# Pair attention: products of four steps an instruction, gram matrices of two chunks in a row

### Which function is being tuned?

```python
p = x[:, ROW, :]
q = x[:, COL, :]                     # ROW, COL: triu_indices(40, k=1), 780 pairs
inner = p * q
h = jax.nn.relu(jnp.einsum('bpe,he->bph', inner, W1) + b1)   # 64 -> 64
logits = jnp.einsum('bph,oh->bpo', h, W2) + b2               # 64 -> 1
attn = jax.nn.softmax(logits, axis=1)
pooled = jnp.sum(inner * attn, axis=1)
return pooled @ Wl.T + bl
```

### What was edited?

The kernel's constants and the order of three kinds of work change. Products: steps 0 to 3 are computed singly, steps 4 to 31 in pairs as before, and from step 32 on four steps an instruction, with the counts of the semaphore that TensorE waits on worked out to match. Gram matrices: chunks n and n + 1 (n even) are computed one behind the other after step 8n + 5, where each chunk n had its own place after step 8n - 5 (after steps 1 and 3 for the first two). Buffers: `xt` has four instead of three, `x_scaled` four instead of one; scaling chunk n waits for the gram matrix of chunk n - 4, not n - 1. The first chunk is scaled after the products of step 3, not step 1. ScalarE makes a small copy ahead of the loop, before it starts the load of W2.

```diff
...
     BLOCK = 32
     BLOCKS = CHUNK_DUOS * FIELDS // BLOCK
+    SINGLE_STEPS = 4
+    PAIR_STEPS = 32
+
     RING = 4
     INNER_RING = 16
-    XT_RING = 3
+    XT_RING = 4
+    SCALED_RING = 4
     SLOTS = 3
     FIRST_DUOS = 4
     FIRST_BLOCKS = FIRST_DUOS * FIELDS // BLOCK
...
         x_rows = [sb(f"x_rows{s}", [P, CHUNK_DUOS * FIELDS]) for s in range(2)]
         xt = [sb(f"xt{s}", [P, CHUNK_DUOS * EXT]) for s in range(XT_RING)]
         inner = sb("inner", [P, INNER_RING * STEP])
-        x_scaled = sb("x_scaled", [P, CHUNK_DUOS * FIELDS])
+        x_scaled = [sb(f"x_scaled{s}", [P, CHUNK_DUOS * FIELDS]) for s in range(SCALED_RING)]
         gram_rows = [sb(f"gram_rows{s}", [P, 2, GRAM_PAIRS, FIELDS]) for s in range(2)]
         gram = sb("gram", [P, STEP_DUOS * SPAN * FIELDS])
         hidden = [sb(f"hidden{s}", [P, STEP]) for s in range(RING)]
...
         inverse = sb("inverse", [TILE, STEP_DUOS * ROUNDS])
         ratio = sb("ratio", [TILE, STEP_DUOS * ROUNDS])
         y_out = sb("y_out", [ROUNDS, P])
+        table_call = sb("table_call", [P, 1])
...
         gram_dram = nc.dram_tensor("gram_dram", (ROUNDS, STEP_DUOS, 2, 2, ROUND_STEPS, SPAN, FIELDS), F32,
                                    kind="Internal").ap()
+        group_at = {s: 1 for s in range(SINGLE_STEPS)}
+        group_at.update({s: 2 for s in range(SINGLE_STEPS, PAIR_STEPS, 2)})
+        group_at.update({s: 4 for s in range(PAIR_STEPS, STEPS, 4)})
+
+
+        inner_counts = {}
+        made = 0
+        for first, steps in group_at.items():
+            extra = 1 if steps > 1 or first % 2 == 0 else 0
+            for s in range(first, first + steps):
+                inner_counts[s, 0] = made + 1 + extra
+                inner_counts[s, 1] = made + 2 + extra
+            made += 2 + extra
+
         def inner_to(s, half):
-
-
-            return 2 + half + (2 * s if s < 2 else 3 * (s // 2) + 2)
+            return inner_counts[s, half]
         TURN_AT = -6
         SPREAD_AT = -2
-        GRAM_AT = -5
-
-        gram_after = {max(n * CHUNK_STEPS + GRAM_AT, 1 + n): n for n in range(CHUNKS)}
+        GRAM_AT = -3
+
+        grams_after = {(n + 1) * CHUNK_STEPS + GRAM_AT: (n, n + 1) for n in range(0, CHUNKS, 2)}
         turn_after = {n * CHUNK_STEPS + TURN_AT: n for n in range(1, CHUNKS)}
         spread_after = {n * CHUNK_STEPS + SPREAD_AT: n for n in range(1, CHUNKS)}
...
         for s in range(STEPS):
             place["layer", s, 0] = len(place)
             place["layer", s, 1] = len(place)
-            if s in gram_after:
-                place["gram", gram_after[s]] = len(place)
+            for n in grams_after.get(s, ()):
+                place["gram", n] = len(place)
         def count_to(*what):
...
                             at = ab * BANK + m * FIELDS
                             last = nc.tensor.matmul(
                                 banks_of("gram", n)[j * TILE:j * TILE + FIELDS, at:at + FIELDS],
-                                x_scaled[rows, duo * FIELDS:(duo + 1) * FIELDS],
+                                x_scaled[n % SCALED_RING][rows, duo * FIELDS:(duo + 1) * FIELDS],
                                 xt[n % XT_RING][rows, duo * EXT:duo * EXT + FIELDS], start=True, stop=True,
                                 tile_position=(ab * TILE, j * TILE))
                 last.then_inc(slots_filled, 1)
...
                 first_layer(s, 1)
                 if s and not (s > ROUND_STEPS and s % ROUND_STEPS == 1):
                     score(s - 1)
-                if s in gram_after:
-                    gram_matrix(gram_after[s])
+                for n in grams_after.get(s, ()):
+                    gram_matrix(n)
             score(STEPS - 1)
             pe.wait_ge(sums_done, SUMS * ROUNDS)
...
                 to, of = rows_of(0, 1, part, FIRST_BLOCKS, BLOCKS)
                 act.dma_start(to, of).then_inc(x_loaded[0], 16)
             act.wait_ge(zeroed, 1)
+            nc.scalar.copy(table_call[:, :], w2_window[:, 0:1])
             for half in range(2):
                 act.dma_start(w2_window[half * HIDDEN:(half + 1) * HIDDEN, QUAD - 1:QUAD],
                               w2.rearrange("o h -> h o")).then_inc(w2_loaded, 16)
...
             for s in range(STEPS):
                 relu(s, 0)
                 relu(s, 1)
-                if s in gram_after:
-                    copy_gram(gram_after[s])
+                for n in grams_after.get(s, ()):
+                    copy_gram(n)
                 for j in range(STEP_DUOS):
                     r, after = (s - EXP_AT[j]) // ROUND_STEPS, (s - EXP_AT[j]) % ROUND_STEPS
                     if r > 0 and after == 0:
...
             def scale_rows(n):
                 if n == 0:
                     dve.wait_ge(wl_loaded, 2 * 16)
-                else:
-
-                    dve.wait_ge(slots_filled, count_to("gram", n - 1))
+                if n >= SCALED_RING:
+                    dve.wait_ge(slots_filled, count_to("gram", n - SCALED_RING))
                 whole = xt[n % XT_RING][:, :].rearrange("p (d f) -> p d f", f=EXT)
-                nc.vector.tensor_scalar(x_scaled[:, :].rearrange("p (d f) -> p d f", f=FIELDS), whole[:, :, 0:FIELDS],
+                nc.vector.tensor_scalar(x_scaled[n % SCALED_RING][:, :].rearrange("p (d f) -> p d f", f=FIELDS), whole[:, :, 0:FIELDS],
                                         wl_col[:, 0:1], None, ALU.mult).then_inc(scaled_ready, 1)
-            def shift_20(to, at, fields):
-                duos = 2 * STEP_DUOS
+            def shift_20(to, at, duos, fields):
                 nc.vector.tensor_tensor(
                     window_view(inner, to + SHIFTS * SPAN, [[PAIRS, duos], [HALF, 2], [1, LAST]]),
                     window_view(fields, at, [[EXT, duos], [SPAN + LAST, 2], [1, LAST]]),
...
                     window_view(fields, at + half * SPAN + 1, [[EXT, duos], [1, SHIFTS], [1, SPAN]]),
                     ALU.mult).then_inc(inner_ready, 1)
-            def first_products(s):
+            def products(s, steps):
+
+                n, in_chunk = s // CHUNK_STEPS, s % CHUNK_STEPS
                 if s == 0:
                     dve.wait_ge(xt_ready, 1)
-                for half in range(2):
-                    shifts_to_19(s * STEP, s * STEP_DUOS * EXT, STEP_DUOS, xt[0], half)
-                    if s == 0 and half == 0:
-                        shift_20(0, 0, xt[0])
-
-            def products(s):
-
-                n, in_chunk = s // CHUNK_STEPS, s % CHUNK_STEPS
-                if in_chunk == 0 or s == FIRST_DUOS // STEP_DUOS:
+                elif in_chunk == 0 or s == FIRST_DUOS // STEP_DUOS:
                     dve.wait_ge(xt_ready, n + 2)
                 if s >= INNER_RING:
-                    dve.wait_ge(slots_filled, count_to("layer", s + 1 - INNER_RING, 1))
+                    dve.wait_ge(slots_filled, count_to("layer", s + steps - 1 - INNER_RING, 1))
                 to = (s % INNER_RING) * STEP
                 at = in_chunk * STEP_DUOS * EXT
                 for half in range(2):
-                    shifts_to_19(to, at, 2 * STEP_DUOS, xt[n % XT_RING], half)
-                    if half == 0:
-                        shift_20(to, at, xt[n % XT_RING])
+                    shifts_to_19(to, at, steps * STEP_DUOS, xt[n % XT_RING], half)
+                    if half == 0 and (steps > 1 or s % 2 == 0):
+
+                        shift_20(to, at, max(steps, 2) * STEP_DUOS, xt[n % XT_RING])
             def softmax_of_round(r):
                 dve.wait_ge(steps_scored, (r + 1) * ROUND_STEPS)
...
             nc.vector.transpose(w1_turned[:, :], w1_rows[:, :]).then_inc(w1_ready, 1)
             extend(0, 0, FIRST_DUOS)
             for s in range(STEPS):
-                if s < 2:
-                    first_products(s)
-                elif s % 2 == 0:
-                    products(s)
+                if s in group_at:
+                    products(s, group_at[s])
                 if s == 0:
                     turn(0, FIRST_BLOCKS, BLOCKS)
                 if s == 1:
                     extend(0, FIRST_DUOS, CHUNK_DUOS)
+                if s == 3:
                     scale_rows(0)
                 if s in turn_after:
                     turn(turn_after[s], 0, BLOCKS)
```

### Where does the old version spend its time?

How to read it: one execution, slowest core, us unless ns; L and a number is a source line. 1 busy time by engine, 2 the same in 40 slices (tenths; PEclk the granted TensorE clock), 3 DMA queues, 4 the chain that set the end, 5 groups by cost and what they waited for, 6 DMA issues and landing times.

```text
span 1094.1 us, 62756 instructions
## 1 busy us (share of the span) xinstructions
PE 1075.6 (98%) x28700; PEld 529.2 (48%) x28700; DVE 1053.5 (96%) x1234; ACT 938.2 (86%) x1154; POOL 0.7 (0%) x6
## 2 busy tenths in 40 slices
PE   6999999999999999999999999999999999999996
PEld 3455444454446444544444444444554464444442
DVE  8999999999999999999999999999999999999992
ACT  4888888888888888888898888888888888888985
POOL 0000000000000000000000000000000000000000
PEclk9999999999999999999999999999999999999998
DMA  3231322313213222232222223122231321322110
GB/s 60 42 63 32 61 43 36 70 31 67 40 29 71 37 60 41 31 65 43 58 38 56 44 39 70 29 59 45 33 71 30 67 43 29 67 43 56 28 19 32
DMA packets 304565, 51.29 MB, mean 47 GB/s; under 512 B 300208, under 2 KB 300208, under 8 KB 304304
## 3 DMA queue, kind: packets, MB, share of 16 engines
q1 hardware_dynamic: 302832, 47.12, 24.6%
q10 hardware_dynamic: 1472, 0.16, 0.1%
HBM read 34.11 MB, written 13.12 MB: 43 GB/s over the span
## 4 chain that ended last, share of the span: by engine, by line
PE 97%; DVE 2%; SPq 0%; DMA 0%; ACT 0%; issue 0%; DVEq 0%; ACTq 0%
PE slot L303 62%; PE logit_bank L323 30%; PE slot L286 4%; DVE inner L465 1%; DMA x_rows<-in_r_x 0%; ACT hidden L376 0%; SPq L240 0%; DVE weighted L530 0%; DVE xt L436 0%; SPq L242 0%; DVE row_max L516 0%; DVE x_scaled L453 0%; PE slot L353 0%; SPq L245 0%; DVE inner L458 0%
## 5 line engine op out<-in xcount | busy, mean ns | idle before, releaser
L376 ACT ACTIVATE hidden<-slot,b_col 128x780 f32<-128x780 f32 x1024 | 876.2, 910 | 117.3 <-PE slot L303 116.5
L465 DVE TENSOR_TENSOR inner<-xt 128x1520 f32<-128x1520 f32 (+1 forms) x514 | 877.5, 1726 | 1.1
L303 PE MATMUL slot<-inner,w_turned 64*32 64x390 f32 x16384 | 788.1, 489 | 2.5 <-DVE inner L465 2.3
L303 PEld LDWEIGHTS slot<-inner,w_turned 64*32 64x32 f32 x16384 | 319.7, 107 | 331.1 <-issue 281.6
L323 PE MATMUL logit_bank<-hidden,w_window 64*32 64x390 f32 x8192 | 448.6, 487 | 0.6 <-ACT hidden L376 0.6
L323 PEld LDWEIGHTS logit_bank<-hidden,w_window 64*32 64x32 f32 x8192 | 160.8, 105 | 176.3 <-issue 80.1
L286 PEld LDWEIGHTS slot<-xt,x_scaled 64*40 64x40 f32 x4096 | 45.8, 118 | 45.5 <-issue 40.0
L368 ACT COPY gram_rows<-slot 128x640 f32<-128x640 f32 x64 | 44.4, 694 | 22.0 <-PE slot L286 22.0
L458 DVE TENSOR_TENSOR inner<-xt 128x80 f32<-128x80 f32 x256 | 60.0, 235 | 0.0
L286 PE MATMUL slot<-xt,x_scaled 64*40 64x40 f32 x4096 | 53.4, 206 | 4.8 <-DVE x_scaled L453 4.8
L436 DVE STREAM_TRANSPOSE xt<-x_rows 128x640 f32<-128x640 f32 (+1 forms) x65 | 53.9, 829 | 4.3 <-DMA x_rows<-in_r_x 4.3
(11 more groups left out here) (32 smaller groups left out, 26.8 us busy)
## 6 DMA issues: line engine op xcount, KB each, us to landing
x_rows<-in_r_x SPq DMA_DIRECT2D x252, 80.0 KB, 2.5
gram<-gram_dram SPq DMA_DIRECT2D x32, 400.0 KB, 3.8
gram_dram<-gram_rows SPq DMA_DIRECT2D x512, 12.5 KB
gram_dram<-gram_rows SPq DMA_DIRECT2D x256, 25.0 KB
x_rows<-in_r_x ACTq DMA_DIRECT2D x2, 60.0 KB, 2.4
x_rows<-in_r_x SPq DMA_DIRECT2D x2, 60.0 KB, 3.3
x_rows<-in_r_x SPq DMA_DIRECT2D x4, 20.0 KB, 2.0
w_rows<-in_L_rec_W ACTq DMA_DIRECT2D x4, 8.0 KB, 2.2
```

The source lines that it names most:

```text
L303: last = nc.tensor.matmul(banks[to:to + QUAD, ab * BANK:ab * BANK + HALF], w1_turned[rows, part * QUAD:(part + 1) * QUAD], inner[rows, at: ...
L376: nc.scalar.activation(hidden[s % RING][:, half * PAIRS:(half + 1) * PAIRS].rearrange("p (a n) -> p a n", a=2), banks_of("layer", s, half) ...
L465: nc.vector.tensor_tensor(window_view(inner, to + half * HALF, [[PAIRS, duos], [SPAN, SHIFTS], [1, SPAN]]), window_view(fields, at + half ...
```

### How long did it take before?

| what | before |
|---|---|
| time, median of 3 runs | 1096.86 us (1096.61 to 1097.03) |
| profiled execution: time, span | 1095.9 us, 1094.1 us |
| busy: TensorE, VectorE, ScalarE | 98%, 96%, 86% |
| chain that ended last: TensorE, VectorE | 97%, 2% |
| one product on VectorE: 760 elements, 1520 elements | 0.936 us, 1.732 us |
| a gram matrix's copy on ScalarE, a ReLU | 0.694 us, 0.910 us |
| mean granted clock of TensorE | 0.995 |

### What did the forecast say?

TensorE was taken to bound the kernel from about 23 us on. 1096.86 less 4.5 for paired gram matrices and 1.0 for the start gave about 1091.4 us, range 1087.5 to 1094.8.

### Did it help?

Slower: a run takes 1.4% more time than it did.

The changed kernel takes 1113.06 us (1112.17 to 1114.53, 4 runs) against 1096.94 us beside it: ratio 1.0145, 95% interval 1.0132 to 1.0157. The forecast was 1091.4 us, faster.

A forecast was written before the change was run, and what follows sets the result against it.

The forecast's parts named there:

- The second of two gram matrices skips TensorE's emptying, 4.5 us in all.: In each of 32 pairs, the second gram matrix skips 0.15 us of TensorE emptying before a tile-shape change; 4.5 us saved.
- late logits: TensorE waits some 0.1 to 0.2 us for logits in most rounds, ending at 1098 us; slower overall had chance 0.06.
- The start gains about 5 us, nearly all given back at the first round's logits; net 1 us.: TensorE about 5 us further by step 8, waits at step 34 for VectorE's logits copy; net 0 to 1.4 us.
- The slow restart: After the step 34 wait for logits, TensorE may restart slowly, as at 22.66 us; no size given.
- the gram matrix put off: Of the about 2.3 us gained by the first logits wait, 0.9 us is gram work merely postponed.
- Products of four steps buy lead and no time.: VectorE runs some seven steps ahead of TensorE, so work saved by four-step products gives lead and no time.
- Loads of rows behind the later stores take VectorE's lead.: Odd chunks' rows, loaded behind a later gram store, take VectorE's lead each round; with TensorE emptying twice, ends at 1098 us.
- The tail.: The last pair of gram matrices, after step 501, should still reach memory and return before the last sums.

### Why was the prediction wrong?

**The main cause.** Two gram matrices in a row are 256 TensorE instructions (a weight load and a matmul, 128 times) in 1.41 us, and TensorE's instructions come from memory in blocks of 256: 228 packets of 16,384 bytes for 58,505 recorded instructions. In the median the load of a block began 0.95 us after TensorE had entered the block before it; the packet took 0.9 to 1.5 us, and where TensorE stopped, it went on 1.2 to 1.7 us after the packet's end. When a block is used up sooner, TensorE stops at the first instruction of the next one: 26 of 226 blocks began with a weight load that came over 0.45 us after the one before, even between two matmuls of one gram matrix. In 25 of them the block before had been used up in 1.4 to 3.3 us; one came far from any pair, behind a packet that began 3.8 us late, for a reason that the trace doesn't show. A period of 16 steps with a pair took 33.85 us in the mean and 33.04 at its shortest, 0.81 us lost in the mean of 28. With the gram matrices apart and all else as changed the kernel took 1095.5 us instead of 1113.1; with the two in a row but half as many matmuls of double width (half of the gram products left out) it took 1082.5 us and no block began with a stop. With the gram matrices apart as in the kernel before, but each matmul cut in two, it took 1188.1 us, and 45 of 258 blocks began with a stop.

A single gram matrix stays just clear of this: 128 instructions take 0.76 us and the other 128 of a block some 2.6 us at the pace of an ordinary step (96 matmul instructions in 1.97 us). The kernel before used up no block in under 2.79 us and had no stop. That is no sharp limit: in the changed kernel, too, some blocks used up in 2.3 to 3.3 us were followed by no stop.

The Trainium skill, page "Runtime: NRT & Kernel Launch", section "Instruction fetch mechanics", says that instructions are refilled in 16 KiB blocks of 256 through the engine's own DMA queue while the current block runs; the trace agrees, with 228 packets of 16,384 bytes. The same section of the Trainium skill says that this fetch is hidden because instructions are issued more slowly than blocks arrive. The measurement differs and decides: it is hidden at an ordinary step's pace, and not at 256 instructions in 1.41 us.

**"The second of two gram matrices skips TensorE's emptying, 4.5 us in all."** The saving is there and the term was too small: an undisturbed pair saves 0.26 us against two single ones, where 0.15 was forecast. The two matrices take 1.41 us together, not twice 0.76, which is the 0.11 that the forecast didn't have. Had no pair stopped, that would have been some 32 x 0.26 = 8.3 us. This is the gain that the stops overran. The step that failed is the one that took the second matrix to cost its matmuls and nothing more: the sum had no term for the supply of instructions, though 128 matmuls with their loads in 1.41 us are the densest stretch of the program. In its place the runs showed stops of 0.81 us a pair in the mean, about 26 us for 32 pairs, and the way forecast to a slower kernel (late logits) was another one.

**"The start gains about 5 us, nearly all given back at the first round's logits; net 1 us."** Right in kind. TensorE began step 8 at 27.93 us instead of 32.68. It then reached early the score that has to wait until VectorE has copied the first round's logits, waited, and went on 2.31 us ahead of the kernel before; 2.3 was forecast. The slow restart, which the forecast named, cost 1.7 us at a granted clock of 0.64 between 84.3 and 89.0 us. With the gram matrix put off, nothing was left of the gain. With the gram matrices apart the whole rest of the change is worth 0.7 us.

**"Products of four steps buy lead and no time."** Right: with products of two steps and the pairs kept the kernel took 1111.7 us, ratio to the kernel before 1.0144 against 1.0145. In the changed kernel VectorE had 24 us less work and waited 45.9 us for scores instead of 12.0.

**"Loads of rows behind the later stores take VectorE's lead."** This was the forecast's strongest way to no gain, by TensorE waiting for the logits in most rounds, and the kernel is slower, but not for that reason. VectorE was early and waited for the scores in 14 of 15 rounds, all but the first, and with the gram matrices apart, the loads of odd chunks still behind a store, there was no loss.

**The tail.** The last pair's matrices were to reach memory and return before the last sums. Their load was issued at 1088.57 us and such a load lands 3.8 us later; the last sums began at 1102.27 us, behind the exponential. Nothing waited for it.

Open: what fills the 1.2 to 1.7 us between the end of the packet and TensorE's next instruction, and whether a load could be started earlier. No run tried either.

### What carries over to other kernels?

When matmuls of one kind are gathered, count the instructions, not only the columns: where TensorE stopped here, the next block of 256 instructions mostly came 2.1 to 3.9 us after the present one was entered, and a stretch that uses up a block in less than that can stop the engine. Short matmuls are then better spread among long ones, or made wider and fewer. An idle TensorE with "issue" as its releaser in the middle of a group that has a single semaphore is the sign; the longest such wait of the first layer's weight loads (1.6 against 0.4 us) told it before any experiment, while the busy share stayed at 98%.

### What did the runs show of the hardware that was not expected?

At 20 and 40 columns the time of these matmuls follows their number, not their columns: 128 matmuls of 40 columns took 1.41 us and 128 of 20 columns 1.48 us, 11.0 and 11.6 ns each with the weight load. At 80 columns the columns count: 64 matmuls took 1.25 us, 19.5 ns each. Halving 40 columns gained nothing; halving the number at twice the width gained 0.16 us.

After a wait of 2.04 us behind a long full stretch the granted clock fell to its lower level, 1.2 GHz: 0.64 in the mean from 84.3 to 89.0 us in the kernel after. The kernel before had 0.54 from 22.7 to 26.0 us behind its wait of 4.83 us. The two stops at blocks' beginnings between 500 and 567 us brought no such fall in the kernel after, whose granted clock was 1.00 there. With the matmuls cut in two, one stop did come ahead of a fall: TensorE idled 1.34 us inside a gram matrix, and the granted clock was 0.50 from 605.6 to 608.9 us.

```profile
605.17 0.21 PE L288 MATMUL slot<-xt,x_scaled 64*40 64x20 f32 x1 [1.34 <-issue]
```

```profile
605.60:608.90 3.30, 3.30 (x48) 1.32 (x40) 3.30 (x5) 2.28 (x4) 0.00 (x0) 0.50 0.21 32
```
